# A pipelined state-space and MLP block: unrolled turns, edge turns in an order of their own, tiled LoRA products, and B and C formed a turn ahead

## What was changed

- The hardware loops over turns 1 to 6 become plain unrolled code on every engine, with three buffers for the input instead of two.
- bc's matmuls move ahead of the second half of the MLP's middle layer. ScalarE forms the newest tap (it was VectorE's), and VectorE adds the other three near the end of the turn before, ahead of the scaling of U.
- Q and U are each scaled by one instruction over 1,024 elements instead of two over 512. The sum of the exponents goes to PSUM, and the clip reads it there.
- Both LoRA products are split into two tiles of 256 tokens, in column groups and in row groups of TensorE.
- The gate is formed in column halves, and the output projection starts after the first. The fourth tile of the MLP's first layer stands behind the sums of squares.
- The first turn has an order of its own, with the MLP ahead of the next sequence's transposes. In the first and the last turn that has a front, VectorE forms some of the imaginary parts that GpSimd formed.
- The bounds of the exponents are reduced once at the end instead of in every turn.

```diff
-        a_th = signal("theta_unclipped", 1)
+        a_th = signal("theta_unclipped", 2)
...
-            (tw2[:], a["theta_w2"]),
+            (tw2[0:LORA, :], a["theta_w2"]),
+            (tw2[HALF:HALF + LORA, :], a["theta_w2"]),
...
-                if not (isinstance(n, int) and n == 0):
-                    v.wait_ge(a_bc.sem, a_bc.at(n, 0))
-                v.wait_ge(t_bc.sem, t_bc.done(n))
-                step(V.tensor_scalar(bcsum[:], bank[2][:], cw[:, 2, PAD:TAPS], None, ALU.mult))
+                v.wait_ge(a_tap.sem, a_tap.done(n))
                 for k in range(PAD - 1, -1, -1):
                     late = PAD - k
...
-                    step(V.tensor_tensor_scan(cum3[:, 1, :], all_ones(T), lz[:], 0.0, ALU.mult, ALU.add))
-                    step(V.tensor_scalar(cum3[:, 0, :], cum3[:, 1, :], SAFE, -SAFE, ALU.min, ALU.max), by=2)
+                    step(V.tensor_tensor_scan(growth[:], all_ones(T), lz[:], 0.0, ALU.mult, ALU.add))
+                    step(V.tensor_scalar(cum3[:, 0, :], growth[:], SAFE, -SAFE, ALU.min, ALU.max), by=2)
...
-                for dst, src in (((Kre, pcs), (Kim, psn)), ((Qre, Rre[:]), (Qim, Rim[:])), ((Ure, Ure[:]), (Uim, Uim[:])))[part]:
-                    step(V.tensor_tensor(dst[:], src, growth[:], ALU.mult), linked=False)
+                dst, pitch, src = ((K, 2 * T, X), (Q, T, R), (U, T, U))[part]
+                first, count = halves[0], len(halves)
+                step(V.tensor_tensor(dst[:, first:first + count, :], view(src, 0, 128, pitch * first, [[pitch, count], [1, T]]),
+                                     view(growth, 0, 128, 0, [[0, count], [1, T]]), ALU.mult), linked=False, by=count)
+
+            def other_half(step, dst, first, second, op, shape):
+                step(V.tensor_tensor(shape(tmpa), *first, ALU.mult), linked=False)
+                step(V.tensor_tensor(shape(tmpb), *second, ALU.mult))
+                step(V.tensor_tensor(dst[:], tmpa[:], tmpb[:], op))
+
+            def whole(t):
+                return t[:]
+
+            def subs(t):
+                return t[:].rearrange("p (c t) -> p c t", t=SUB)
+
+            def rotated_im(n):
+                v.wait_ge(c_in.sem, c_in.done(n))
+                v.wait_ge(a_trig.sem, a_trig.done(n))
+                other_half(chain(s_rim, 0), Rim, (cres[:], psn), (cims[:], pcs), ALU.add, whole)
+
+            def b_times_rotated_im(n):
+                v.wait_ge(b_in.sem, b_in.done(n))
+                v.wait_ge(s_rot.sem, s_rot.done(n))
+                other_half(chain(s_im, EDGES.index(n)), Uim, (bres[:], Rim[:]), (bims[:], Rre[:]), ALU.add, whole)
+
+            def b_and_k_im(n):
+                step = chain(s_im, EDGES.index(n))
+                step.count[0] = 3
+                br, bi = (view(x, 0, 128, SUB - 1, [[SUB, NSUB], [0, SUB]]) for x in (bres, bims))
+                step.link()
+                v.wait_ge(s_kq.sem, s_kq.at(n, 2))
+                other_half(step, Bim, (subs(Kim), br), (subs(Kre), bi), ALU.subtract, subs)
...
+            def gated(n, p):
+
                 step = chain(s_gate, n)
-                step.count[0] = half
-                v.wait_ge(t_y.sem, t_y.at(n, half + 1))
-                step(V.tensor_tensor(gT[:, half, :], bank[6 + half][:], z2s[p][:, half, :], ALU.mult), linked=False)
+                v.wait_ge(t_y.sem, t_y.done(n))
+                for lo in (0, T // 2):
+                    cols = slice(lo, lo + T // 2)
+                    for half in range(2):
+                        step(V.tensor_tensor(gT[:, half, cols], bank[6 + half][:, cols], z2s[p][:, half, cols], ALU.mult),
+                             linked=False)
...
+            def early_layernorm(n):
+                if n < SEQS:
+                    layernorm(n, n % XBUFS, 16 * (n // XBUFS) + 16)
+
+            def pipelined(n, p, pq, stored, has_back, has_front, has_next):
 
                 def gates(slot):
                     if has_back:
-                        gated(n - 1, pq, 0)
-                        gated(n - 1, pq, 1)
+                        gated(n - 1, pq)
                     if has_front:
                         h0_low(n, 0)
 
-                if has_front:
-                    bc_taps(n)
-                if next_loaded is not None:
-                    layernorm(n + 1, 1 - p, next_loaded)
+                if has_next:
+                    early_layernorm(n + 1)
                 if has_back:
                     for h in EMPTIED:
                         g_base(n - 1, True, h)
@@ -790,31 +829,74 @@
                 if has_front:
                     h0_low(n, 1)
                     h0_low(n, 2)
+                    decayed(n, 0, (0,))
                     h0_low(n, 3)
-                    decayed(n, 0)
-                if next_loaded is not None:
+                    decayed(n, 0, (1,))
+                if has_next:
                     xn_low(n + 1)
                 if has_back:
                     mean_squares(n - 1)
                 if has_front:
                     decayed(n, 1)
                     h1_low(n, 0)
-                if has_back:
+                if has_front and not has_next:
+                    b_times_rotated_im(n)
+                    h1_low(n, 1)
                     final(n - 1, pq, stored)
-                if has_front:
-                    h1_low(n, 1)
-                if next_loaded is not None:
-                    dt_input(n + 1)
-                if has_front:
-                    x_times_dt(n, p)
-                if next_loaded is not None:
-                    dt_steps(n + 1)
-                if has_front:
                     h1_low(n, 2)
                     decayed(n, 2)
                     h1_low(n, 3)
-                    largest(n)
-                    add_mlp(n, p)
+                    b_and_k_im(n)
+                    add_mlp(n, n % XBUFS)
+                    x_times_dt(n, p)
+                    largest()
+                    return
+                if has_back:
+                    final(n - 1, pq, stored)
+                if has_front:
+                    h1_low(n, 1)
+                if has_next:
+                    dt_input(n + 1)
+                if has_front:
+                    x_times_dt(n, p)
+                if has_next:
+                    dt_steps(n + 1)
+                if has_front:
+                    h1_low(n, 2)
+                    h1_low(n, 3)
+                if has_next:
+                    bc_taps(n + 1)
+                if has_front:
+                    decayed(n, 2)
+                    add_mlp(n, n % XBUFS)
+
+            def first_turn(n, p):
+                early_layernorm(n + 1)
+                thetas(n)
+
+                def lows(slot):
+                    if slot < 2:
+                        h0_low(n, 2 * slot)
+                        h0_low(n, 2 * slot + 1)
+
+                phases(n, lows)
+                exponents(n, True)
+                rotated_im(n)
+                decayed(n, 0)
+                xn_low(n + 1)
+                decayed(n, 1)
+                h1_low(n, 0)
+                b_times_rotated_im(n)
+                h1_low(n, 1)
+                dt_input(n + 1)
+                x_times_dt(n, p)
+                dt_steps(n + 1)
+                h1_low(n, 2)
+                h1_low(n, 3)
+                bc_taps(n + 1)
+                decayed(n, 2)
+                b_and_k_im(n)
+                add_mlp(n, n % XBUFS)
...
             dt_steps(0)
-            pipelined(0, 0, 1, None, False, True, 16)
-            with v.Fori(0, SEQS // 2 - 1) as i:
-                pipelined(2 * i + 1, 1, 0, 16 * i + 1, True, True, 16 * i + 32)
-                pipelined(2 * i + 2, 0, 1, 16 * i + 1, True, True, 16 * i + 32)
+            first_turn(0, 0)
+            for i in range(SEQS // 2 - 1):
+                pipelined(2 * i + 1, 1, 0, 16 * i + 1, True, True, True)
+                pipelined(2 * i + 2, 0, 1, 16 * i + 1, True, True, True)
             last = SEQS // 2 - 1
...
+            def newest_tap(n):
+                act.wait_ge(t_bc.sem, t_bc.done(n))
+                step(a_tap, A.activation(bcsum[:], bank[2][:], ACT.Copy, scale=cw[:, 2, PAD:TAPS]))
...
-                step(a_th, A.activation(tin[:], bank[3][:], ACT.Identity, bias=base[:, 0:1]))
+                for lo, of in ((0, bank[3]), (T // 2, bank[1])):
+                    cols = slice(lo, lo + T // 2)
+                    step(a_th, A.activation(tin[:, cols], of[:, cols], ACT.Identity, bias=base[:, 0:1]))
...
+            def first_turn(n, p):
+                silu_x(n, p, 0)
+                silu_x(n, p, 1)
+                silu_bc(n, True)
+                tanh_lora(n)
+                dt_repeated(n)
+                theta_input(n)
+                mlp_high(a_h0, t_h0, h0h, n, (0, 1))
+                silu_z(n, p)
+                mlp_high(a_h0, t_h0, h0h, n, (2, 3))
+                decay_rate(n)
+                normalised(n + 1, (n + 1) % XBUFS)
+                trig(n)
+                decays(n, True, 0)
```

(91 more changed lines are left out.)

179 lines of the change are left out of this document (93 added, 86 removed).

## The computation

```python
xn = layernorm(x)
zxbcdt = xn @ in_proj_w.T
z, xBC, dt = split(zxbcdt);  dt = softplus(dt + dt_bias)
xBC = silu(conv_b + sum(shift(xBC, k) * conv_w[:, k] for k in range(4)))
x_ssm, B, C = split(xBC)             # B, C as 32 complex numbers, for 4 heads
theta = clip(theta_base + tanh(xn @ theta_w1) @ theta_w2, -pi/2, pi/2)
log_z = complex(-(lambda_base + eta * theta**2) * dt, theta * dt)
cum = cumsum(log_z)
S[t] = sum(exp(cum[t] - cum[s]) * B[s] * x_ssm[s] * dt[s] for s <= t)
y = real(C . S) + D * x_ssm
g = y * silu(z);  g = g * rsqrt(mean(g * g) + eps) * norm_w
h = s0 * ([xn, -xn] @ sign(k0));  h = 2 * relu(h)
h = s1 * (h @ sign(k1));          h = 2 * relu(h)
out = x + g @ out_proj_w.T + s2 * (h @ sign(k2))
```

## Where the time went without the edit

| what | value |
|---|---|
| time, median of 3 runs | 372.28 us (367.29 to 373.07) |
| the profiled execution's own time | 364.21 us |
| its span | 361.6 us |
| TensorE, VectorE, ScalarE, GpSimd busy, share of the span | 83%, 75%, 48%, 55% |
| a steady turn, 181.90 to 219.10 us: TensorE, VectorE, ScalarE, GpSimd busy | 35.98, 31.90, 21.58, 24.85 us of 37.20 |
| granted TensorE clock in that turn, and from 219.10 to 256.00 us | 1.00 and 0.95 |
| the first LoRA matmul at 182.48 us, and after the loop's return at 221.84 us | 0.40 and 0.62 us |

### Profiler output for the unedited kernel

How to read it: one execution, slowest core, us unless ns; L and a number is a source line. 1 busy time by engine, 2 the same in 40 slices (tenths; PEclk the granted TensorE clock), 3 DMA queues, 4 the chain that set the end, 5 groups by cost and what they waited for, 6 DMA issues and landing times.

```text
span 361.6 us, 9844 instructions
## 1 busy us (share of the span) xinstructions
PE 301.3 (83%) x3887; PEld 211.1 (58%) x3887; DVE 270.0 (75%) x661; ACT 173.9 (48%) x305; POOL 199.6 (55%) x172
## 2 busy tenths in 40 slices
PE   0477079998999898999999997989998999884780
PEld 0353035776577655675667665766676667643670
DVE  2698767698869896798789885789698968973321
ACT  0306752477446834486438732683467446651010
POOL 0000399318881789138952896078926891499201
PEclk9999759999999999999999998999999999998996
DMA  6200400131113110320113011311032101300001
GB/s 179 53 1 4 106 9 0 34 83 38 29 32 77 44 32 8 77 67 2 29 54 96 2 29 33 92 29 29 3 82 66 31 2 46 75 8 24 2 2 34
DMA packets 19095, 14.81 MB, mean 41 GB/s; under 512 B 5045, under 2 KB 14826, under 8 KB 19050
## 3 DMA queue, kind: packets, MB, share of 16 engines
q1 hardware_dynamic: 16090, 13.67, 14.6%
q10 hardware_dynamic: 2960, 0.49, 0.8%
HBM read 3.67 MB, written 2.10 MB: 16 GB/s over the span
## 4 chain that ended last, share of the span: by engine, by line
PE 50%; DVE 34%; issue 6%; ACT 3%; POOL 3%; DMA 2%; SPq 1%; DVEq 0%; POOLq 0%
PE bank L1295 11%; PE bank L1341 7%; PE bank L1342 7%; PE bank L1350 4%; PE bank L1428 3%; PE bank L1443 3%; DVE GT L677 3%; DVE bcsum L558 3%; DVE phl L572 3%; DVE cum L604 3%; PE bank L1360 2%; DVE gT L734 2%; DVE h0l L742 2%; DVE cum L605 2%; PE bank L1293 2%
## 5 line engine op out<-in xcount | busy, mean ns | idle before, releaser
L1341 PE MATMUL bank<-h0h,W 128*128 128x512 f16 x128 | 50.0, 390 | 2.2 <-DVE h0l L742 1.4
L1342 PE MATMUL bank<-h0l,W 128*128 128x512 f16 x128 | 49.8, 389 | 0.0
L1162 POOL TENSOR_TENSOR btmp<-cres,Xre 128x512 f32<-128x512 f32 x8 | 10.2, 1272 | 71.0 <-ACT Xre L1010 71.0
L1295 PE MATMUL bank<-XW,xh 128*128 128x256 f16 x256 | 48.7, 278 | 0.0
L1137 POOL TENSOR_TENSOR rstd<-vare,minus_half 128x4 f32<-128x4 f32 x8 | 8.4, 1049 | 53.2 <-DVE negmean L507 53.2
L1295 PE MATMUL bank<-XW,xl 128*128 128x256 f16 x128 | 35.5, 277 | 0.0
L1042 ACT ACTIVATE h1h<-bank 128x512 f16<-128x512 f32 x32 | 19.0, 593 | 32.2 <-PE bank L1342 31.3
L1295 PEld LDWEIGHTS bank<-XW,xh 128*128 128x128 f16 x256 | 25.4, 99 | 6.8 <-issue 0.2
L742 DVE SCALAR_TENSOR_TENSOR h0l<-bank,h0h 128x512 f16<-128x512 f32 x32 | 22.1, 689 | 8.1 <-ACT h0h L1042 7.8
L742 DVE SCALAR_TENSOR_TENSOR h1l<-bank,h1h 128x512 f16<-128x512 f32 x32 | 22.0, 686 | 7.2 <-ACT h1h L1042 7.0
L677 DVE TENSOR_TENSOR GT<-bank,const 128x512 f32<-128x512 f32 x32 | 19.8, 681 | 8.9 <-PE bank L1370 8.9
(11 more groups left out here) (201 smaller groups left out, 916.7 us busy)
## 6 DMA issues: line engine op xcount, KB each, us to landing
xtok<-in_x SPq DMA_DIRECT2D x8, 256.0 KB, 2.7
cres<-bc SPq DMA_DIRECT2D x32, 64.0 KB, 2.1
cims<-bc SPq DMA_DIRECT2D x32, 64.0 KB, 2.1
bres<-bc SPq DMA_DIRECT2D x32, 64.0 KB, 2.4
bims<-bc SPq DMA_DIRECT2D x32, 64.0 KB, 2.1
out<-osb SPq DMA_DIRECT2D x8, 256.0 KB, 2.3
const<-constants SPq DMA_DIRECT2D x1, 576.0 KB, 5.6
KT<-in_in_proj_w SPq DMA_DIRECT2D x1, 320.0 KB
```

The source lines that it names most:

```text
L1295: last = M.matmul(dst, tok(x, c, k), w[:, k, :], start=False, stop=(k == TAPS - 1 and q == 2))
L1341: M.matmul(bank[4 + f % 2][:], w, h0h[:, k, :], start=(k == 0), stop=False)
L1342: last = M.matmul(bank[4 + f % 2][:], w, h0l[:, k, :], start=False, stop=(k == MT - 1))
```

## Timing with the edit

Change in run time: -2.4%.

The kernel before took 369.78 us in the runs beside it (median of 4), the changed one 358.52 us (358.37 to 358.88): a ratio of 0.976, with a 95% interval of 0.9725 to 0.9795. About 25 us were forecast. Ratios here leave out executions slowed by a lower granted clock, such as the 372.28 and 373.07 us of before, which medians include, so the gain is 11.3 us by the medians but about 9 us by the ratio. Measured again later the changed kernel took 358.11 us, against 367.47 us before, a ratio of 0.973 (0.969 to 0.977).

A forecast was written before the change was run, and what follows sets the result against it. The prediction took TensorE to bound the steady turns, busy for 35.98 of 37.20 us. Its terms, 7 + 6 + 5 - 3.5 + 5 + 5, gave about 25 us off a median of 372.28: 347 us, range 337 to 359.

The forecast's parts named there:

- Loop returns: At two loop returns, unrolling drops 2.05 us of issue plus about 1.4 us of half-clock matmuls, twice: 7 us.
- Last front turn: In the last turn GpSimd's half of U falls to VectorE, from an 8.6 us chain; B and K follow: 5 us.
- Steady turns: TensorE bounds them, busy 35.98 of 37.20 us; 6 us from waits, 5 us from LoRA, 3.5 us back.
- removed waits: Column halves of gT, the fourth h0 tile behind the sums and the PSUM clip take 6 of 8.3 us.
- LoRA: Both products as two tiles: if these overlap, half of 1.12 us and some 0.3 us go, in seven turns: 5 us.
- less 3.5 us: bc's matmuls no longer cover add_mlp at the turn's end: about 0.5 us of new wait a turn, 3.5 us back.
- bc's taps a turn ahead: Moving the taps off the turn's front earns little, because theta still waits for z, dt and LoRA.
- the new wait for add_mlp: At the turn's end, without bc's matmuls to cover add_mlp: about 0.5 us a turn.
- First turn: MLP work fills TensorE's 10.0 us idle stretch, but VectorE takes over half of each rotation and becomes the limit: 5 us.

## Afterwards

### Why the prediction was right in direction and too large

The main cause of the measured gain is the unrolling of the hardware loops: the kernel before with nothing else changed took 360.08 us against 366.76 us, a ratio of 0.982, where the whole change has 0.976. All the rest of the change, reordering, tiling, one-instruction scaling and shared rotations, leaves the changed kernel only some 2 to 4 us below that, by ratios that were measured apart. What it won in the last front turn went again in the first turn and in stretches at half clock, and in the steady turns it won nothing.

The forecast of 347 us took 25 us off; about 9 us came. That 358.52 us still lies inside the stated range, 337 to 359 us, is owed to the width of the range and not to the sum. The 25 us were also taken off 372.28 us, while most other executions of the kernel before took 364 to 369 us; taken off those, the forecast would have been near 342 us and further away.

- **Loop returns, forecast 7 us: right in size.** The two turns behind a return took 39.58 and 40.93 us instead of 37.25, 6.0 us together, and unrolled alone the kernel gained 6.7 us. The forecast counted a stretch at half clock behind each return; the trace has it behind the second alone (the first LoRA matmul took 0.39 us behind the first return and 0.62 us behind the second).
- **Last front turn, forecast 5 us: right.** It fell from 37.68 to 33.69 us. With both rotations on GpSimd again it took 36.30 us, so the sharing is worth 2.6 us; the other 1.4 us were not separated.
- **Steady turns, forecast 6 us from removed waits plus 5 us from LoRA, less 3.5 us: wrong, the first step that failed.** I read TensorE's 35.98 busy us of 37.20 as the bound, and subtracted its waits and its saved work from the time. (LoRA's own working, half of 1.12 us and 0.3 us in seven turns, gives 6 us and not 5.) But for the stretches at half clock, the turns stayed at 37.1 to 37.3 us. Up to the scan of the exponents two chains of nearly one length decide, through theta and through y, and the scan starts 16.24 us behind add_mlp where it was 16.28 us. TensorE's work in that part can be taken away for nothing: without the skip products, 1.76 us a turn, the turns stayed at 37.30 us and one wait grew from 0.7 to 2.5 us. LoRA's tiles lie there too; untiled, a turn is 0.27 us longer, not 0.65. Behind the scan work does count, if not in full: with the sums of squares cut to one matmul, 1.6 us less, the turns fell to 36.46 us. But there the change also added work: it took away 0.67 us of waiting for the tiles of h0, and put bc's 0.65 us of matmuls, which had run beside add_mlp, in front of it.
- **bc's taps a turn ahead: the forecast that this earns little in a steady turn was right**, and so was the size of the new wait for add_mlp, 0.40 us a turn where 0.5 us were forecast. With bc alone put back, the steady turns were 37.28 us and the kernel took 353.89 us, 4.2 us less than the changed one. A part of that loss is the first turn's (1.4 us in the traces) and the rest goes with the clock stretches below.
- **First turn, forecast 5 us faster: wrong in sign.** It became 2.7 us longer (70.57 against 67.87 us to its end), and 1.3 us in a second trace (69.19 us). The prediction said that VectorE would become the limit, and did not add up its work: beside the three halves of the rotations it also took bc's taps, and from the first clip on was busy for 20.73 of 23.30 us, after 12.18 of 20.60. With the halves back on GpSimd in that turn alone it ended at 66.91 us and the kernel took 354.56 us, against 358.11 for the changed one; a part of this difference is again fewer stretches at half clock.

The first of VectorE's halves was also slower than it looks. In the changed kernel, with GpSimd multiplying at the same time, two of its operations took 1.75 and 1.63 us, where the other seven of that turn took 0.68 to 0.69 us:

```profile
47.87 1.75 DVE L658 TENSOR_TENSOR tmpb<-cims,X 128x512 f32<-128x512 f32 x1
49.66 1.63 DVE L659 TENSOR_TENSOR R<-tmpa,tmpb 128x512 f32<-128x512 f32 x1
```

The Trainium skill, SBUF — State Buffer, in SBUF: two separate sides, states that VectorE and GpSimd share one pair of ports as an exclusive lock: of a VectorE operation with two inputs in SBUF and a GpSimd operation that reads SBUF, the one that starts first holds it for its whole length, and the other waits. The trace agrees with that: both operations have two such inputs and overlap GpSimd's products, which took 1.80 and 1.70 us beside 1.27 us elsewhere, and the four end in turns, at 49.07 (GpSimd), 49.62, 50.74 (GpSimd) and 51.29 us.

The sum in the traces is +2.7 us (first turn), -6.0 (loop returns), +2.9 (two half-clock stretches), -0.3 (steady turns otherwise), -4.0 and -0.2 (last front turn and tail), together -4.9 us, the difference of the spans. The timed runs differ by about 9 us by the ratio, and by 9.4 us in the later measurement. The timed executions of before were not traced, so where those lose their further time stays open; over their spans they show a granted clock of 0.942 to 0.956 in the later measurement, where the traced one shows 0.962.

### What to carry to other kernels

An engine that is busy for 97% of a turn need not bound it: ask for each piece of work whether it stands ahead of or behind the point where the chain through the other engines rejoins, and take one piece away on either side to see which counts. When work is moved from an engine that is the limit to one that is idle, add up the receiver's whole load in that stretch, with what the two slow each other by. And price the loop itself: here the plain unrolling was worth more than all of the reordering.

### What the runs showed of the hardware

A loop's return cost 2.0 us of idle on TensorE each time, and in one of two cases also a stretch at half clock (a granted clock of 0.50 from 221.90 to 225.00 us): the turns behind took 2.3 and 3.7 us more. The first return of the kernel before, on TensorE, where no such stretch followed:

```profile
145.02 0.39 PE L1281 MATMUL bank<-xh,TW 128*48 128x512 f16 x1 [2.04 <-issue]
```

In some turns the clock falls from 2.4 to 1.2 GHz behind the sums of squares, sixteen matmuls of one column that run without a gap, and stays there for about 3.3 us, which costs a turn 1.4 us. Here in the changed kernel, TensorE's timeline of turn 2:

```profile
126.21 1.84 PE L1568 MATMUL bank<-const,gsq 128*128 128x1 f32 x16
...
128.25 0.63 PE L1458 MATMUL bank<-xl,W 128*128 128x512 f16 x1
...
131.54 0.38 PE L1469 MATMUL bank<-h0l,W 128*128 128x512 f16 x1
```

The 512-column matmul takes 0.63 us there and 0.38 us after, and the granted clock from 128.40 to 131.30 us is 0.50. No such stretch appears behind the sums in the traces with one matmul, or with 16-bit squares, in their place. But with the sixteen matmuls as they are, the steady turns of the untiled kernel, of the one with bc at the turn's end, of the one with z behind LoRA, and of the kernel before and its unrolled form have none either, so what decides it is open.
